# The last mixture of experts of a four-layer Flamingo kernel: rows sorted by expert, two experts per token

## The chip, the core and the metric

The kernel runs on one core of a Trainium2 chip. A core has TensorE (PE, with its weight loads PEld), VectorE (DVE), ScalarE (ACT), GpSimd (POOL) and SyncE (SP), each with its own instruction stream; they meet through semaphores. SP issues the plain transfers between DRAM and the on-chip memory SBUF; PE writes to PSUM, in eight banks of 128 x 512 f32. The metric is device time in microseconds (us) of one execution, lower is better.

## The reference

Four layers act on x of shape (4, 512, 128). Each adds a gated attention and a gated feed-forward to x, each on a layer norm of x. The feed-forward of the last layer, which the change touches, is a mixture of eight experts:

```
logits = xf @ gate_w + gate_b                     # 2048 tokens x 8 experts
top_vals, top_idx = top_k(logits, 2)
gates = softmax(logits with all but the two largest at -inf)
out = 0
for e in range(8):
    h = gelu(xf @ w1[e] + b1[e])                  # 128 -> 512
    y = h @ w2[e] + b2[e]                         # 512 -> 128
    out = out + gates[:, e:e+1] * y
x = x + tanh(g_ffn[3]) * out
```

Six of the eight gates of a token are zero. All is float32. The feed-forward of the third layer is another mixture of eight experts whose gates are all in use.

## The kernel before

Tokens are 16 row tiles of 128 (NT), in B = 4 batches of T = 4. x and its normalised form xn lie in SBUF as 128 x 16 x 128, xnT is the transposed form. LAYERS lists the parts in order; each engine runs its function of each part after the other (`layers`), so an engine's program order is the order of the parts, and a part starts when `turn_done` says that the x it needs is there.

The last part is ("moe3", 0), behind ("norm", 7). Before it runs `norm`: statistics and scaling on DVE, a power on POOL, four transposes per batch on PE, a copy to xnT on ACT. `moe3` and `moe2` share their code: `moe_sync`, `moe_tensor`, `moe_scalar` and `moe_vector` with `which` = 1 or 0. In `moe_tensor` the logits of all 16 row tiles go to bank 7 (L2183). Then a loop of four turns, two experts in a turn, goes over 8 (expert, batch) units. For each, `up` makes four matmuls of 128 x 512 columns (L2203, the weights are the stationary side), ACT applies Gelu with the bias (L2248), and `down`, one unit behind, makes 16 matmuls of 128 columns (L2215). An f32 matmul appears as two passes in the trace. On DVE `add_up` adds the bias b2 (L2319) and accumulates with the gate as a per-row factor (L2323), each expert for every token, whether its gate is zero or not. The gates come from L2283 to L2302: MAX8 and FIND_INDEX8 per row tile, a mask and a softmax. SP loads an expert's weights when PE is done with the one in its place (L2170). At the end x is updated per batch (L2337) and stored (L2478).

SP's other work: `attend_sync` loads the bias of each row tile (L468) in the first and in the third layer, four tiles ahead, and sits idle in between. `mats` holds the matrices of all layers; those of the first two layers lie in front and are not read any more when the third starts.

## Time and profile before

| | us |
|---|---|
| median of 3 runs | 2009.05 (2003.1 to 2009.08) |
| the profiled execution | 2003.72 |
| its span, first to last instruction | 2001.9 |
| from the last attention's new x to the end | 257.0 |
| mean granted TensorE clock | 0.92 |

Times in the trace are counted from the start of the span. An engine's busy time leaves out register, semaphore and DMA-issuing instructions. Matmuls are pipelined, so a busy PE is not PE at its peak. The granted clock is a share of 2.4 GHz, and 0.5 is the other level, 1.2 GHz.

### The profile page before, as it was taken

The page shows a single profiled execution, that of the slowest core. Times are in us where ns is not written, and L with a number is a line of the kernel's source. Part 1 is how long each engine was busy: PE and PEld are TensorE (multiplying, and loading weights), DVE is VectorE, ACT ScalarE, POOL GpSimd, SP SyncE. Part 2 cuts the span into 40 slices and gives each one's busy share as a digit, 9 for nine tenths or more (in the row PEclk, how much of TensorE's full clock was granted, in tenths as well). Part 3 has the DMA queues.
Part 4 walks back from the last instruction along what each step waited for, and adds up shares of the span by engine and source line. Part 5 has one row for each costly group of instructions (what it writes and reads, how often), then busy time and mean ns, then how long its engine had stood idle before and what let it go on. Part 6 is the DMA issues. An engine that isn't in the chain of part 4 may idle for free.

```text
span 2001.9 us, 34092 instructions
## 1 busy us (share of the span) xinstructions
PE 1717.9 (86%) x12914; PEld 1194.2 (60%) x12914; DVE 1072.0 (54%) x2737; ACT 925.9 (46%) x2114; POOL 465.9 (23%) x606
## 2 busy tenths in 40 slices
PE   6865275999999999997888966779999995889998
PEld 4643163777776776775456754546666663267776
DVE  6946855664664664664776748853333333232223
ACT  5854311663663663663765546622222222534442
POOL 3233011341441441443123338600000003000000
PEclk8987566999999999998999988879999997889999
DMA  6400000000000000000000013100000000000000
GB/s 238 148 1 0 0 1 0 2 1 1 1 2 1 2 2 1 1 2 1 1 1 1 1 54 107 57 32 17 16 31 16 16 0 0 22 1 21 21 21 21
DMA packets 11363, 43.21 MB, mean 22 GB/s; under 512 B 3424, under 2 KB 3552, under 8 KB 10720
## 3 DMA queue, kind: packets, MB, share of 16 engines
q1 hardware_dynamic: 11232, 41.44, 6.0%
q8 instruction: 85, 1.39, 0.3%
q14 instruction: 46, 0.38, 0.1%
HBM read 40.39 MB, written 1.05 MB: 21 GB/s over the span
## 4 chain that ended last, share of the span: by engine, by line
PE 73%; DVE 13%; ACT 5%; POOL 5%; issue 4%; DMA 0%; DVEq 0%; POOLq 0%; SPq 0%; ACTq 0%
PE psum L2215 11%; PE psum L1352 7%; PE psum L1306 7%; PE psum L1313 6%; PE psum L2196 5%; PE psum L2198 5%; PE psum L2203 5%; PE psum L1280 3%; DVE xn L238 2%; DVE junk L1138 2%; PE psum L1320 1%; POOL rstd L282 1%; PE psum L1361 1%; ACT work L624 1%; PE psum L1286 1%
## 5 line engine op out<-in xcount | busy, mean ns | idle before, releaser
L1257 POOL TENSOR_SCALAR work<-work 128x589 f32<-128x589 f32 x256 | 191.8, 763 | 390.4 <-DVE work L1462 390.4
L2215 PEld LDWEIGHTS psum<-work 128*128 128x128 f32 x2048 | 237.5, 192 | 26.8 <-issue 26.8
L1457 DVE TENSOR_SCALAR_CACHE_REDUCE work<-psum 128x589 f32<-128x589 f32 x256 | 191.0, 766 | 111.6 <-PE psum L1306 111.6
L2215 PE MATMUL psum<-work 128*128 128x128 f32 x2048 | 237.7, 275 | 0.0
L1406 ACT ACTIVATE work<-work 128x589 f32<-128x589 f32 x256 | 200.3, 790 | 50.6 <-DVE work L1457 50.1
L2244 ACT ACTIVATE work<-psum 128x512 f32<-128x512 f32 x128 | 76.5, 597 | 247.0 <-PE psum L2198 247.0
L1306 PE MATMUL psum<-work 64*128 64x384 f32 (+1 forms) x1024 | 161.9, 434 | 3.4 <-DVE work L1457 3.4
L2310 DVE TENSOR_TENSOR work<-work,psum 128x512 f32<-128x512 f32 x128 | 88.1, 688 | 133.4 <-ACT work L2244 133.0
L1352 PE MATMUL psum<-work 128*64 128x128 f32 (+1 forms) x2560 | 154.2, 275 | 0.7 <-DVE work L1468 0.4
L1352 PEld LDWEIGHTS psum<-work 128*64 128x64 f32 (+1 forms) x2560 | 138.8, 136 | 17.5 <-issue 16.1
L1414 ACT COPY work<-psum 128x512 f32<-128x512 f32 x192 | 100.1, 594 | 96.4 <-PE psum L1313 96.4
L1313 PE MATMUL psum<-ident,work 128*128 128x128 f32 x1024 | 139.2, 279 | 0.0
L2248 ACT ACTIVATE work<-psum,work 128x512 f32<-128x512 f32 x128 | 86.0, 689 | 103.4 <-PE psum L2203 101.1
L2196 PE MATMUL psum<-xnT,work 128*128 128x512 f32 x256 | 132.3, 599 | 0.7 <-DVE work L2310 0.7
L2198 PE MATMUL psum<-xnT,work 128*128 128x512 f32 x256 | 131.4, 595 | 0.0
L1306 PEld LDWEIGHTS psum<-work 64*128 64x128 f32 x1024 | 88.1, 186 | 68.1 <-issue 22.1
L1313 PEld LDWEIGHTS psum<-ident,work 128*128 128x128 f32 x1024 | 109.9, 141 | 20.1 <-issue 16.5
L2203 PE MATMUL psum<-xnT,work 128*128 128x512 f32 x256 | 116.3, 599 | 2.9 <-ACT work L2248 2.9
L325 PE MATMUL psum<-ident,xn 128*128 128x128 f32 x128 | 31.0, 390 | 91.8 <-DVEq L252 72.1
L2319 DVE TENSOR_TENSOR work<-psum,rows 128x512 f32<-128x512 f32 x32 | 22.1, 692 | 160.6 <-PE psum L2215 160.6
L2198 PEld LDWEIGHTS psum<-xnT,work 128*128 128x128 f32 x256 | 48.9, 191 | 61.8 <-issue 61.8
L859 POOL MEMSET work<- 128x2048 f32 x1 | 1.8, 1805 | 350.3 <-DVEq L2341 350.3
(362 smaller groups left out, 3010.6 us busy)
## 6 DMA issues: line engine op xcount, KB each, us to landing
work<-in_bias_dram SPq DMA_DIRECT2D x32, 616.0 KB, 3.7
work<-in_experts_dram SPq DMA_DIRECT2D x8, 768.0 KB, 4.4
work<-in_experts_dram SPq DMA_DIRECT2D x8, 514.0 KB, 3.6
mats<-in_mats_dram SPq DMA_DIRECT2D x1, 2560.0 KB, 10.7
mats<-in_mats_dram SPq DMA_DIRECT2D x1, 2048.0 KB, 11.2
rows<-in_rows_dram SPq DMA_DIRECT2D x1, 1160.0 KB, 7.8
x<-in_x_dram SPq DMA_DIRECT2D x1, 1024.0 KB, 5.7
out_dram<-x SPq DMA_DIRECT2D x4, 256.0 KB, 2.7
```

What stands on the lines that cost most here:

```text
L1257: pool.tensor_scalar(probs, probs, rec_a[:, d % T, j:j + 1], 1.0, ALU.mult, ALU.mult)\
L1306: ins_ = pe.matmul(psum[:, base + first:base + past], qT_a[at, p, t * P:t * P + P], kT_a[at, p, first:past], start=True, stop=True)
L1313: ins_ = pe.transpose(bank(to)[:, c * P:c * P + P], pr_a[:, d % T, j, c * P:c * P + P], ident[:, :])
L1352: ins_ = pe.matmul(bank(7)[DH * j:DH * j + DH, t * P:t * P + P], v_a[0:n, c, (2 * p + j) * DH:(2 * p + j) * DH + DH], probs, start=(c == 0 ...
L1406: act.activation(pr_a[:, d % T, j, :], pr_a[:, d % T, j, :], ACT.Exp, scale=-1.0, bias=nm_a[:, d % T, j:j + 1], accum_out=sums_a[:, d % T, ...
L1414: act.copy(pT_a[:, i, j, :], bank(bank_at)).then_inc(a_act_pT.sem, 1)
L1457: dve.tensor_scalar(pr_a[:, d % T, j, :], psum[:, scores_at(j)], -1.0, None, ALU.mult, ALU.min, accum_out=nm_a[:, d % T, j:j + 1]).then_in ...
L2196: pe.matmul(bank(2 * (k % 2)), wts[:, e, f * P:f * P + P], xnT[:, b * S:b * S + S], start=True, stop=True)
L2198: ins_ = pe.matmul(bank(2 * (k % 2) + 1), wts[:, e, FF + f * P:FF + f * P + P], xnT[:, b * S:b * S + S], start=True, stop=True)
L2203: ins_ = pe.matmul(bank(k % 4), wts[:, e, f * P:f * P + P], xnT[:, b * S:b * S + S], start=True, stop=True)
L2215: ins_ = pe.matmul(bank(4 + i % 2)[:, t * P:t * P + P], h_m[:, i % 2, f, t * P:t * P + P], wts[:, e, off + f * P:off + f * P + P], start=( ...
L2310: dve.tensor_tensor(h_m[:, i % 2, f, :], sg[:, k % 2, :], bank(2 * (k % 2) + 1), ALU.mult)\
```

## The change

`moe3` gets code of its own; that of `moe2` is what was shared before, with `which` = 0. For each token the two chosen experts alone are computed:

- DVE picks the two largest logits per token (`choose`) and keeps running counts per expert (`past3`); PE sums them over rows with a triangular matrix (`ranks`), so that each (token, choice) gets a place in the list of its expert (`place`). Each expert has 2048 places in a DRAM buffer `slots`. The two gates are a sigmoid of the gap of the two logits, on ACT.
- POOL sends each row of xn twice to `slots`, with its gate and its return address, by 32 indirect transfers of 128 rows of 520 bytes (`moe3_pool`). `slots` was filled by SP behind the first attention (`fill_slots`), with zeros and with return addresses of a dump area, so that places that stay empty do no harm.
- DVE makes a table (`tile_table`) for 39 tiles of 128 places: 32 full ones and 7 for the parts left over by eight experts. For each tile: the first row in `slots`, the columns of its expert's weights, the columns of its bias b2. A full 39 tiles run, whatever the numbers.
- For each tile SP loads a register from the table and fetches 128 rows; PE transposes them; DVE copies the expert's up weights (512 columns, at a column that a register gives) and the transposed rows; PE makes four up matmuls of 128 columns and three tiles later four down matmuls, whose weights are also found by a register; ACT applies Gelu in four pieces; DVE adds b2 and scales by the gate (`weigh`); POOL scatters the 128 result rows to `parts` in DRAM by their return addresses.
- At the end SP reads `parts` back in four transfers, and DVE adds each token's two rows and updates x.

All eight experts' weights (4.2 MB) are loaded into the dead front of `mats` at the start of `moe2` (`load_experts`). The loop over tiles is written out, and its table entries are read by `value_load`: one each on SP, PE and ACT and two on DVE for a tile. To stay within the number of semaphores, several of other parts are merged (`f_pe`, `f_act`, `slot_in`, `w_ready`, `s_masked`, `gates_ready`), with counts that keep the moment of each wait.

The core of the diff:

```diff
+        TILES = 2 * NT + E - 1
+        ROW = D + 2
+        UPS, HS, XS, YS = 3, 3, 8, 4
+        slots = nc.dram_tensor("slots", (SLOTS, ROW), F32, kind="Internal").ap()
+        parts = nc.dram_tensor("parts", (DUMP + SLOTS, D), F32, kind="Internal").ap()
...
+            sp.dma_start(by_row[:, :, 0:D], filler[:, :].unsqueeze(1).to_broadcast([P, SLOTS // P, D]))\
+                .then_inc(m_filled, 16)
+            sp.dma_start(by_row[:, :, D:ROW], dump_row[:, :, :]).then_inc(m_filled, 16)
...
         def moe3_sync(sp, use, done):
-            moe_sync(sp, 1, done)
+            sp.wait_ge(m_sent, 16 * 2 * NT)
+            sp.wait_ge(m_table, 1)
+            for i in range(TILES):
+                if i >= 4:
+                    sp.wait_ge(slot_in[i % 4], BIASES + 16 * (i // 4))
+                if i >= XS:
+                    sp.wait_ge(m_out[i % YS], 16 * ((i - XS) // YS + 1))
+                first = sp.value_load(table[0:1, 0, i:i + 1], min_val=0, max_val=SLOTS - P)
+                sp.dma_start(tile3[:, i % XS, :], slots[ds(first, P), :]).then_inc(slot_in[i % 4], 16)
...
+            for b in range(B):
+                pool.wait_ge(m_packed, b + 1)
+                pool.wait_ge(m_slot, b + 1)
+                for n in range(b * T, b * T + T):
+                    for k in range(2):
+                        pool.indirect_dma_start(slots, bass.IndirectOffsetOnAxis(slot3[:, n, k:k + 1], 0),
+                                                pack[:, n, k, :], None).then_inc(m_sent, 16)
+            for i in range(TILES):
+                pool.wait_ge(m_y, i + 1)
+                pool.indirect_dma_start(parts, bass.IndirectOffsetOnAxis(tile3[:, i % XS, D + 1:D + 2].bitcast(U32), 0),
+                                        y3[:, i % YS, :], None).then_inc(m_out[i % YS], 16)
...
+            def up(i):
+                pe.wait_ge(m_xT, 2 * (i + 1))
+                if i >= UPS:
+                    pe.wait_ge(m_gelu, i - UPS + 1)
+                for f in range(NF):
+                    ins_ = pe.matmul(bank(i % UPS)[:, f * P:f * P + P], w13[:, i % 3, f * P:f * P + P], xT3[:, i % 3, :],
+                                     start=True, stop=True)
+                ins_.then_inc(m_up, 1)
...
+            for i in range(TILES + 3):
+                if i < TILES:
+                    turn(i)
+                if 1 <= i <= TILES:
+                    up(i - 1)
+                if i >= 3:
+                    down(i - 3)
...
+            def take_turn(i):
+                at = dve.value_load(table[0:1, 1, i:i + 1], min_val=0, max_val=(E - 1) * W3)
+                if i >= 3:
+                    dve.wait_ge(m_up, i - 2)
+                dve.tensor_copy(w13[:, i % 3, :], mats[:, ds(at, FF)]).then_inc(m_xT, 1)
+                dve.wait_ge(m_turned, i + 1)
+                dve.tensor_copy(xT3[:, i % 3, :], bank(4 + i % 2)[:, 0:P]).then_inc(m_xT, 1)
+
+            def weigh(i):
+                at = dve.value_load(table[0:1, 2, i:i + 1], min_val=ROW_AT["L3_ffn_b2"][0],
+                                    max_val=ROW_AT["L3_ffn_b2"][0] + (E - 1) * D)
+                dve.wait_ge(m_down, i + 1)
+                if i >= YS:
+                    dve.wait_ge(m_out[i % YS], 16 * (i // YS))
+                y = y3[:, i % YS, :]
+                step(dve.tensor_tensor(y, bank((3, 7)[i % 2])[:, 0:D], rows[:, ds(at, D)], ALU.add))
+                dve.tensor_scalar(y, y, tile3[:, i % XS, D:D + 1], None, ALU.mult).then_inc(m_y, 1)
...
+            for b in range(B):
+                choose(b)
+                if b >= 1:
+                    place(b - 1)
+            place(B - 1)
+            tile_table()
+            dve.wait_ge(m_table, 1)
+            dve.wait_ge(m_weights, 16 * 4)
+            for i in range(TILES + 3):
+                if i < TILES:
+                    take_turn(i)
+                if i >= 3:
+                    weigh(i - 3)
```

Three places in the order of instructions. First DVE in the loop of the last mixture. `work` is the large SBUF buffer, `e3_y`, `m_down` and the like are semaphores, ISA and REGISTER_ALU are register operations. Before, one (expert, batch) unit:

```order
L2315 REGISTER_ALU
L2319 TENSOR_TENSOR work<-psum,rows 128x512 [waits e3_y]
L99 REGISTER_ALU
L2323 ISA [waits dve_step]
L2323 SCALAR_TENSOR_TENSOR work<-work 128x128
L2323 ISA
L2323 SCALAR_TENSOR_TENSOR work<-work 128x128
```

Now, on DVE, one tile (`take_turn`, then `weigh`):

```order
L2516 TENSOR_LOAD work
L2516 ISA x2
L2519 ISA [waits m_up]
L2519 COPY work<-mats 128x512
L2521 COPY work<-psum 128x128 [waits m_turned]
L2524 TENSOR_LOAD work
L2524 ISA x2
L2530 ISA [waits m_out3,m_down]
L2530 TENSOR_TENSOR work<-psum,rows 128x128
L2531 TENSOR_SCALAR work<-work 128x128 [waits dve_step]
```

DVE's part of a unit of 512 tokens became a part of a tile of 128 rows, with two register loads (TENSOR_LOAD) in it and two waits that hold its registers' operations.

Second POOL at the end of its program. Before, the powers of the last two norms were the last:

```order
L862 TENSOR_TENSOR work<-work,head_in_group 128x308 x3
L871 TENSOR_TENSOR work<-work,rows 77x8 [waits g_copied]
L871 TENSOR_TENSOR work<-work,rows 77x8 x63
L282 TENSOR_TENSOR rstd<-varr,expo 128x4 [waits var_ready] x8
L125 UNCONDITIONAL_BRANCH
```

Now the sends and the scatters follow them:

```order
L285 TENSOR_TENSOR rstd<-varr,expo 128x4 [waits var_ready] x8
L2341 IOTA work 128x32 [waits turn_done]
L2350 DMA slots<-work 17280x130 [waits m_packed,m_slot,m_filled,m_rows]
L2350 DMA slots<-work 17280x130 x7
L2350 DMA slots<-work 17280x130 [waits m_slot,m_packed]
L2350 DMA slots<-work 17280x130 x7
...
L2354 DMA parts<-work 21376x128 [waits m_y] x39
```

The 32 sends stand in four groups of eight, each behind the slots of its batch, and a scatter waits for its tile's result.

Third PE, one tile in the loop over tiles, where `slot_in1` says that the rows have landed:

```order
L2380 MATMUL psum<-ident,work 128x128 [waits m_xT,slot_in1]
L2387 MATMUL psum<-work 128x128 [waits m_gelu,m_xT]
L2387 MATMUL psum<-work 128x128 x3
L2392 TENSOR_LOAD work
L2392 ISA x2
L2397 ISA [waits m_y,m_gelu]
L2397 MATMUL psum<-mats,work 128x128
L2397 ISA
L2397 MATMUL psum<-mats,work 128x128
```

PE's unit of 4 wide and 16 narrow matmuls became a tile of one transpose, four up and four down matmuls (two of the four are shown), with a register load between up and down.

## Rows read from the trace of the kernel before

**Rows 1.** The page, part 1: busy us, share of span, instructions by engine.

```profile
PE 1717.9 (86%) x12914; PEld 1194.2 (60%) x12914; DVE 1072.0 (54%) x2737; ACT 925.9 (46%) x2114; POOL 465.9 (23%) x606
```

**Rows 2.** Stretches of the last feed-forward: length, busy (instructions) by engine.

```profile
core 0: us, PE busy (x) PEld busy (x) DVE busy (x) ACT busy (x) POOL busy (x), PEclk, DMA share, GB/s
1744.90:1772.90 28.00, 16.01 (x56) 11.74 (x56) 18.01 (x112) 5.93 (x9) 4.03 (x4) 0.59 0.11 39
1772.90:1996.00 223.10, 221.04 (x1272) 161.53 (x1272) 58.60 (x160) 89.09 (x130) 0.00 (x0) 1.00 0.05 14
```

**Rows 3.** Timeline, one unit of the body: start, length, engine, operation, idle before.

```profile
1780.03 3.60 PE L2203 MATMUL psum<-xnT,work 128*128 128x512 f32 x8
1780.38 0.69 DVE L2319 TENSOR_TENSOR work<-psum,rows 128x512 f32<-128x512 f32 x1 [8.25 <-PE psum L2215]
...
1781.22 1.14 DVE L2323 SCALAR_TENSOR_TENSOR work<-work 128x128 f32<-128x128 f32 x4 [0.15 <-DVE work L2319]
...
1783.47 3.73 PE L2215 MATMUL psum<-work 128*128 128x128 f32 x32
...
1787.04 3.60 PE L2203 MATMUL psum<-xnT,work 128*128 128x512 f32 x8
...
1801.41 0.35 SPq L2170 DMA_DIRECT2D work<-in_experts_dram  x1
```

**Rows 4.** Timeline of the head, DVE and PE.

```profile
1756.14 1.11 DVE L238 TENSOR_SCALAR xn<-x,mv,rstd 128x128 f32<-128x128 f32 x4 [1.12 <-POOL rstd L282]
...
1757.37 1.11 PE L325 MATMUL psum<-ident,xn 128*128 128x128 f32 x4 [1.32 <-DVEq L252]
...
1758.27 6.83 PE L2183 MATMUL psum<-mats,xnT 128*128 128x8 f32 x32
...
1765.47 1.19 DVE L2286 MAX8 work<-work 128x8 f32<-128x8 f32 x16
...
1766.77 0.16 DVE L2289 FIND_INDEX8 work<-work 128x8 uint32<-128x8 f32 x1
...
1769.00 0.23 DVE L2291 CAST work<-work 128x128 f32<-128x128 uint32 x1
...
1769.26 0.29 DVE L2294 TENSOR_TENSOR work<-pick,work 128x128 f32<-128x128 f32 x1
```

**Rows 5.** Groups of instructions from 1740 us: busy us, mean ns of one.

```profile
L2248 ACT ACT_TABLE_LOAD x4 | 5.1, 1283 | 22.2 <-PE psum L2203 22.2
...
L2337 DVE SCALAR_TENSOR_TENSOR x<-work,tg,x 128x512 f32<-128x512 f32 x4 | 2.7, 748 | 0.0
...
L946 DVE COPY work<-psum 128x512 f32<-128x512 f32 x1 | 0.7, 692 | 6.5 <-PE psum L903 6.5
...
L2235 ACT ACTIVATE work<-work 128x128 f32<-128x128 f32 x1 | 0.3, 309 | 10.2 <-DVE work L2297 10.2
```

**Rows 6.** The same for POOL over the span.

```profile
L282 POOL TENSOR_TENSOR rstd<-varr,expo 128x4 f32<-128x4 f32 x36 | 36.5, 1014 | 159.8 <-DVE varr L231 159.8
```

**Rows 7.** DMA issues: count, KB each, median us from issue to landing.

```profile
mats<-in_mats_dram SPq DMA_DIRECT2D x1, 2560.0 KB, 10.7
...
work<-in_mask_dram SPq DMA_DIRECT2D x16, 38.5 KB, 3.6
...
ctxT<-in_ctxT_dram SPq DMA_DIRECT2D x1, 154.0 KB, 2.3
```

**Rows 8.** Two stretches of 4 us, columns as in rows 2.

```profile
1232.00:1236.00 4.00, 2.70 (x62) 1.88 (x59) 3.90 (x7) 3.80 (x11) 3.35 (x3) 1.00 0.52 172
1312.00:1316.00 4.00, 1.78 (x8) 0.98 (x6) 2.51 (x14) 1.02 (x2) 1.73 (x2) 0.50 0.00 0
```

**Rows 9.** Timeline of the tail.

```profile
1996.02 2.74 DVE L2337 SCALAR_TENSOR_TENSOR x<-work,tg,x 128x512 f32<-128x512 f32 x4
```

**Rows 10.** Waits of SP: us in total, times, longest.

```profile
SPq L468 <- DVE x L2080: 1098.5, 1, 1098.5
SPq L2170 <- PE psum L2215: 457.5, 12, 70.5
```

More of the change, by code:

```diff
@@ new lines, in moe2_vector @@
+            dve.wait_ge(e_exps, 1)
+            step(dve.tensor_reduce(sm, pr, X, ALU.add))
+            step(dve.reciprocal(sm, sm))
+            step(dve.tensor_tensor(pr, pr, sm.unsqueeze(2).to_broadcast([P, n2, E]), ALU.mult))
+            both = mw["pr"].rearrange("p (n k e) -> p n k e", n=NT, e=E)
+            step(dve.tensor_tensor(cw, both[:, :, 0, :], both[:, :, 1, :], ALU.mult))
+            step(dve.tensor_reduce(sm[:, 0:NT], cw, X, ALU.add))
+            step(dve.tensor_scalar(sm[:, 0:NT], sm[:, 0:NT], 1e-9, None, ALU.add))
@@ L2304, in gate @@
+            step(dve.reciprocal(sm[:, 0:NT], sm[:, 0:NT]))
+            step(dve.tensor_tensor(cw, cw, sm[:, 0:NT].unsqueeze(2).to_broadcast([P, NT, E]), ALU.mult))
             def gate(r, i):
@@ L2324, in add_up @@
                                                     in1=acc[:, n, :], op0=ALU.mult, op1=ALU.add)
-                ins_.then_inc(s.acc.sem, 1)
-            with step.loop(E // 2, IB * which) as r:
+                ins_.then_inc(e_acc.sem, 1)
+            with step.loop(E // 2, 0) as r:
                 for i in range(IB + 1):
-                    if which == 0 and i < IB:
+                    if i < IB:
                         gate(r, i)
@@ new lines, in moe2_vector @@
+            dve.sem_inc(turn_done, 1)
+        TILES = 2 * NT + E - 1
[3 more added lines that the diff above has]
+        parts = nc.dram_tensor("parts", (DUMP + SLOTS, D), F32, kind="Internal").ap()
+        sw3 = carve({"pack": NT * 2 * ROW, "tile": XS * ROW, "xT": 3 * P, "w1": 3 * FF, "h": HS * FF, "y": YS * D, "back": NT * 2 * D,
+                     "lg": NT * E, "top": NT * E, "idx": NT * E, "idxf": NT * E, "hot": NT * 2 * E, "both": NT * E,
+                     "past": (NT + 1) * E, "at": NT * E, "mine": NT * 2 * E, "place": NT * 2, "slot": NT * 2,
+                     "gap": NT * 2, "tri": P, "base": E, "steps": NT, "upto": E * E, "count": E, "over": E * NT,
+                     "tiles": E, "sums": E * E, "ends": E, "done": TILES * E, "full": TILES * E, "which": TILES,
+                     "first": TILES, "kind": TILES, "at3": 3 * TILES, "table": 3 * TILES})
@@ new lines, in moe3_tensor, with logits, ranks, turn @@
+        def moe3_tensor(pe, use, done):
+            pe.wait_ge(turn_done, done)
+            pe.wait_ge(mats_loaded[5], 16)
+            ones = earlier[:, 1, 0:P]
+            def logits(b):
+                pe.wait_ge(xnT_ready, xnT_count(7) - B + b + 1)
+                for n in range(b * T, b * T + T):
+                    ins_ = pe.matmul(bank(2 + b)[:, n % T * E:n % T * E + E], xnT[:, n * P:n * P + P], mat("L3_ffn_gate_w", 0, E),
+                                     start=True, stop=True)
+                ins_.then_inc(m_logits, 1)
+            def ranks(b):
+                pe.wait_ge(m_hot, b + 1)
+                to = bank(6 + b % 2)[:, 0:T * E]
+                pe.matmul(to, tri3, sw3["both"][:, b * T * E:(b + 1) * T * E], start=True, stop=False)
+                pe.matmul(to, ones, sw3["past"][:, b * T * E:(b + 1) * T * E], start=False, stop=True)\
+                    .then_inc(m_ranks, 1)
+            def turn(i):
+                pe.wait_ge(slot_in[i % 4], BIASES + 16 * (i // 4 + 1))
+                if i >= 2:
+                    pe.wait_ge(m_xT, 2 * (i - 1))
+                pe.transpose(bank(4 + i % 2)[:, 0:P], tile3[:, i % XS, 0:D], ident[:, :]).then_inc(m_turned, 1)
+            def up(i):
[4 more added lines that the diff above has]
+                    ins_ = pe.matmul(bank(i % UPS)[:, f * P:f * P + P], w13[:, i % 3, f * P:f * P + P], xT3[:, i % 3, :],
+                                     start=True, stop=True)
+                ins_.then_inc(m_up, 1)
+            def down(i):
+                at = pe.value_load(table[0:1, 1, i:i + 1], min_val=0, max_val=(E - 1) * W3)
+                pe.wait_ge(m_gelu, i + 1)
+                if i >= 2:
+                    pe.wait_ge(m_y, i - 1)
+                for f in range(NF):
+                    ins_ = pe.matmul(bank((3, 7)[i % 2])[:, 0:D], h3[:, i % HS, f, :], mats[:, ds(at + (FF + f * P), P)],
+                                     start=(f == 0), stop=(f == NF - 1))
+                ins_.then_inc(m_down, 1)
+            for b in range(B):
+                logits(b)
+                if b >= 1:
+                    ranks(b - 1)
+            ranks(B - 1)
+            pe.matmul(bank(0)[0:1, 0:E], earlier[:, 1, 0:1], past3[:, NT, :], start=True, stop=True)\
+                .then_inc(m_ranks, 1)
+            pe.wait_ge(m_table, 1)
+            pe.wait_ge(m_weights, 16 * 4)
+            for i in range(TILES + 3):
[5 more added lines that the diff above has]
+                    down(i - 3)
@@ new lines, in moe3_scalar @@
+        def moe3_scalar(act, step, use, done):
+            act.wait_ge(turn_done, done)
+            act.wait_ge(m_rows, 1)
+            for b in range(B):
+                act.wait_ge(xn_ready, 7 * B + b + 1)
+                own = slice(b * T, b * T + T)
+                act.copy(pack[:, own, :, 0:D], xn[:, own, :].unsqueeze(2).to_broadcast([P, T, 2, D]))
+                act.wait_ge(m_gap, b + 1)
+                act.activation(pack[:, own, :, D], gap3[:, own, :], ACT.Sigmoid).then_inc(m_packed, 1)
+            act.wait_ge(m_table, 1)
+            act.wait_ge(m_weights, 16 * 4)
+            for i in range(TILES):
+                at = act.value_load(table[0:1, 1, i:i + 1], min_val=0, max_val=(E - 1) * W3)
+                act.wait_ge(m_up, i + 1)
+                if i >= HS:
+                    act.wait_ge(m_down, i - HS + 1)
+                for f in range(NF):
+                    ins_ = act.activation(h3[:, i % HS, f, :], bank(i % UPS)[:, f * P:f * P + P], ACT.Gelu,
+                                          bias=mats[:, ds(at + (2 * FF + f), 1)])
+                ins_.then_inc(m_gelu, 1)
```

406 lines of the change are left out of this document (221 added, 185 removed).

## The prediction

> **What bounds the kernel now.** I read the page's busy shares first, then a table of the last stage by stretches, then its timeline. The page of the profile [rows 1] says 86% PE, but that is an average over stages; what the change touches is the last one. Its stretches [rows 2] are a head of 28.0 us from the last attention's new x (1744.9) to the steady expert work, a body of 223.1 us, and a tail of 5.9 us. In the body PE is busy 221.04 of 223.10 us at a granted clock of 1.00 (the 2.4 GHz level), DVE 58.6 and ACT 89.1. One unit of the body (an expert on a batch of 512 tokens) repeats every 7.0 us [rows 3]: 8 passes of 512 columns (3.60 us) and 32 passes of 128 columns (3.73 us), two passes for each f32 matmul. ACT and DVE wait for PE. So 32 units of 7.0 us are 224 us of pure TensorE work, and three quarters of it is for experts whose gate is zero.
>
> **What is removed.** The body's matmuls, its activations and its accumulation: 1772.9 to 1996.0. The tail stays. From the head the normalisation stays; it ends on DVE at 1757.3 and on PE at 1758.5 [rows 4].
>
> **What is added, in the order in which it ends.** My sum starts at 1757.3 and follows the one chain that each piece waits for.
>
> 1. Routing on DVE. The logits of one batch are 8 of 32 passes that took 6.83 us [rows 4], 1.7 us, so the first are there at 1760.2. `choose` has 14 small operations, 4 of them MAX8, and 4 pairs MATCH/FIND: 4 of 16 MAX8 are 0.3 us (1.19 for all), 4 finds 0.6 (0.16 each), and ten more at some 0.2 us with their gaps (the cast takes 0.23 and an operation on 128 columns 0.29; these have 4 to 64) [rows 4]; 2.8 us for a batch. `place` is 4 such, 0.9 us. The first slots are out after two `choose` and one `place`, 6.5 us: 1766.7. All four batches and the 17 operations of the tile table end by about 1780 on DVE.
>
> 2. Thirty-two indirect sends on POOL, 128 rows each, one after the other. No row shows an indirect transfer. From below, SP's issue of a plain transfer of 128 rows is 0.35 us [rows 3]. From above stands a whole small transfer from issue to landing, 3.6 us for the mask's 38.5 KB [rows 7]. POOL's own software operation on 128 partitions, the power on 128x4, takes 1.01 us for four columns [rows 6] and is the nearest row, since its time is not one of columns; I take a little more, 1.3 us. 32 x 1.3 = 41.6, since 8 sends (10.4 us) outlast DVE's 3.6 us for the next batch's slots: 1808.3. The last lands 2.3 us later (154 KB in 2.3 us [rows 7]): 1810.6. SP waits for all of them (m_sent) and nothing of the experts can start earlier.
>
> 3. The first tile: a register load, an issue of 0.35, a landing of 2.3. A load of a register from a table in SBUF is in no row either. Below, a register operation that hides in the 0.15 us between dependent instructions; above, a whole small transfer, 2.3 us [rows 7]. The nearest row in which an engine fetches something for itself is ACT's table load, 1.28 us [rows 5]; I take 1.0. First tile in SBUF: 1814.3. The Trainium skill, "DMA: Bandwidth & Descriptors", section "Latency and other measured facts", gives a tensor load a floor of about 600 ns; with its figure, and the loads in turn with the work, the tiles of step 4 would be an estimated 1.8 + 1.2 = 3.0 us each and the sum 1952. No row here shows such a load.
>
> 4. Thirty-nine tiles. PE: one transpose and 16 passes of 128 columns at 0.117 us (3.73 us for 32 [rows 3]), 2.0 us, plus its waits and a load that runs partly under the four up matmuls: 2.4 to 3.1 us at the upper clock level. ACT: 4 x 0.31 us [rows 5] and a load, 2.3 to 2.6. SP: load and issue, 1.5. POOL: 1.3. DVE has the most: the copy of 512 columns 0.43 us (from the cast's 0.23 for 128 columns against 0.29 for a two-input operation, so 0.52 ns a column and 0.16 fixed [rows 4]; 0.69 if it ran like the PSUM copy [rows 5]), the copy out of PSUM 0.29, the add 0.29, the scale 0.30, some 0.5 us of semaphore gaps: 1.8 us, and **two** register loads. If the loads run in turn with the work, T = 1.8 + 2 x 1.0 = 3.8; if they run ahead under it, about 2.6. I take T = 3.3 us: 39 x 3.3 = 128.7, and 3 us for filling: 1946.0. PE then is busy 2.0 of 3.3 us, 60%; in a stretch of 4 us with 2.70 us busy, 68%, the clock was 1.00 [rows 8], so I count the upper level.
>
> 5. Out again: the last scatter 1.3 + 2.3, then four reads of 512 KB each (together 2 MB; 10.0 us, a little under the 10.7 of 2,560 KB in one [rows 7]), one add and one update of 0.69 and 0.75 us [rows 5], and the output's 3.1 us after the last x, as in the tail now (1998.76 to 2001.9 [rows 9]): 1946.0 + 3.6 + 10.0 + 1.5 + 3.1 = **1964.2**, against a span of 2001.9: 37.7 us less.
>
> **What costs nothing, and its cover.** The fill of 17,280 slots (8.8 MB, and as many 8-byte writes) is issued by SP behind the last bias load of the first attention; the next transfer SP issues there waits 1098.5 us [rows 10]. Without that cover it would be some 37 us at 240 GB/s for the large part. The 4.2 MB of weights are issued behind the two loads that the first MoE starts with, and SP then waits up to 70.5 us for PE before its next load there [rows 10]; without that cover 17 us. Instruction fetches share the queues during both; 0 to 5 us. The merged semaphores keep each wait's moment: 0. The new setup operations fall into POOL's idle time before its first copy: 0. POOL's last power of the last normalisation stands before its sends in program order and is over before DVE's last scaling starts at 1756.14 [rows 4]: 0.
>
> **A rule against it.** The scatter and the sends are made by POOL while DVE copies. The rows show POOL's power at a mean of 1.01 us in 36 cases, with DVE at work beside it [rows 6], which says nothing of transfers. The Trainium skill, "SBUF — State Buffer", section "SBUF: two separate sides", says that a transfer issued from GpSimd is held up while VectorE runs an SBUF-to-SBUF f32 copy, about 620 ns alone and 3,100 ns beside one. By its longer figure 32 sends would be an estimated 99 us instead of 41.6. It is a rival below, priced from rows.
>
> **Rivals.** Each time is the span that comes out with the forecast's other terms.
>
> - *Loads run ahead of the engines' work.* T falls to 2.4, where PE's passes bound it, 39 x 0.9 = 35 us less, and with sends at 1.0 us another 10: 1919. For it: register arithmetic before the add's dependent operation hides in 0.15 us today [rows 3]. Against: that arithmetic reads no memory.
> - *The two loads of a tile on DVE take the place of PE as the bound, on the slower side.* Place: `take_turn` and `weigh`. With the loads in series T = 1.8 + 2L; the whole gain is used up at T = 3.3 + 37.7/39 = 4.27, that is from L = 1.23 us on. At L = 1.6, T = 4.8: 1964 + 58 = 2022; at the upper bound 2.3, T = 6.4 and 2085. For it: ACT's table load takes 1.28 us. Against: it needs the loads not to overlap at all.
> - *POOL held up by DVE's copies* (the rule's effect). At the row's 3.6 us a send, 32 sends take 115 us instead of 42, the last scatter 2.3 more, and a tile can't be under 3.6: 1964 + 76 + 12 = 2052. It decides from 1.3 + 37.7/33 = 2.4 us a send. By the Trainium skill's figure on the page named above it would be an estimated 2023.
> - *The clock stays at 1.2 GHz in the tiles.* Passes of half the speed make 2 x 2.0 = 4.0 us of a tile, with waits and load T = 4.2 to 5.2: 1999 to 2038. For it: in a stretch with 1.78 of 4 us busy the clock was 0.50 [rows 8]. Against: at that clock PE would be busy nearly all the time, and the stretch with 2.70 us busy was granted 1.00.
> - *It doesn't do what it says:* only if the number of tiles followed the data. The loops run 39 tiles whatever the router picks, against 128 (16 row tiles x 8 experts) now, so no.
>
> **How the numbers follow.** The forecast (1945 to 1995) has 0.43, the fast rival with what lies between (1900 to 1945) 0.23, a near miss within 6 us of today 0.06, DVE's loads 0.15, POOL held up 0.08, the low clock 0.05. Faster than by 0.3% (about what a measurement of this kernel can tell from no change) is 0.43 + 0.23 = 0.66, same 0.06, slower 0.28. The profiled execution took 2003.72 us, 1.8 more than its span, and lies at the low end of the runs (2003.1 to 2009.08, median 2009.05). 1964.2 + 1.8 = 1966.0; two of three runs lie 5 us higher, so I put 1968. Its own range, from the ends of T (2.6 to 3.8), is 1938 to 1988; the range that should hold 8 in 10 reaches over most of the fast case and half of the slow ones: 1915 to 2035.
>
> **What would show it.** Right: POOL's sends start near 1767, cost about 1.3 us each and end near 1808; the first transpose of a tile near 1815; tiles every 3.3 us with DVE the busiest in sequence and PE at 1.00; everything before 1757 unchanged within a few us. Wrong: sends that are 2.4 us or more apart, tiles over 4.3 us apart, a clock of 0.5 in the tiles, or a stage before 1745 that grew (fetches beside the fill).

## The result, and the profile after

The changed kernel takes **1920.32 us** (median of 4 runs, 1919.17 to 1922.1), the kernel before beside it 2006.89 us (2003.1 to 2009.08): a ratio of 0.957, interval 0.956 to 0.9585, some 87 us less. The profiled execution took 1919.17 us with a span of 1917.4, against 2003.72 and 2001.9 before. The forecast said 1968, and 38 us less in the span, where 84.5 were measured: the direction was right, the size less than half.

Part 1 of the page after, which answers [rows 1]:

```profile
PE 1582.8 (83%) x12315; PEld 1115.6 (58%) x12315; DVE 1074.7 (56%) x2804; ACT 884.0 (46%) x2145; POOL 534.9 (28%) x681
```

The last feed-forward by stretches, which answers [rows 2]: head, sends, the wait for the first tile, the 39 tiles, the tail. Columns: stretch, length, busy time (instructions) of the engines, granted clock, DMA share, GB/s.

```profile
1749.40:1772.40 23.00, 12.29 (x53) 10.93 (x54) 17.31 (x117) 5.58 (x9) 4.22 (x5) 0.50 0.00 1
1772.40:1813.00 40.60, 3.06 (x14) 2.66 (x14) 11.01 (x64) 1.36 (x3) 31.11 (x32) 0.50 0.15 51
1813.00:1817.20 4.20, 0.01 (x1) 0.04 (x1) 0.00 (x0) 0.00 (x0) 0.00 (x0) 0.50 0.11 32
1817.20:1902.30 85.10, 82.19 (x663) 78.50 (x663) 47.45 (x155) 45.77 (x157) 36.48 (x38) 0.96 0.23 60
1902.30:1917.40 15.10, 0.00 (x0) 0.00 (x0) 5.50 (x8) 0.00 (x0) 0.96 (x1) 0.60 0.60 217
```

The 223.1 us of expert work are now 85.1 us, and TensorE is busy 82.19 of them; the forecast had it at 60%. The price is 45 us in which TensorE is busy for 3 (second and third line), and a tail of 15.1 us instead of 5.9.

The timeline of the sends and of the first tile (start, length, engine, line, operation, idle time before it and its releaser):

```profile
1772.42 1.24 POOL L2350 DMA_INDIRECT slots<-work  x1 [11.68 <-DVE work L2482]
1773.95 0.96 POOL L2350 DMA_INDIRECT slots<-work  x1 [0.30 <-issue]
...
1812.01 0.96 POOL L2350 DMA_INDIRECT slots<-work  x1 [0.30 <-issue]
1815.27 4.76 SPq L2332 DMA_DIRECT2D work<-slots  x5
...
1817.19 0.45 PE L2380 MATMUL psum<-ident,work 128*128 128x128 f32 x1 [37.91 <-DMA work<-slots]
```

A send holds GpSimd for 0.96 us and 0.30 us pass before the next: one every 1.27 us. One tile in the steady part, VectorE and TensorE (it answers [rows 3]):

```profile
1857.40 0.43 DVE L2519 COPY work<-mats 128x512 f32 x1 [0.46 <-PE psum L2387]
1857.74 0.28 DVE L2521 COPY work<-psum 128x128 f32<-128x128 f32 x1
...
1857.93 0.27 PE L2380 MATMUL psum<-ident,work 128*128 128x128 f32 x1
...
1858.08 1.16 PE L2387 MATMUL psum<-work 128*128 128x128 f32 x8
1858.26 0.29 DVE L2530 TENSOR_TENSOR work<-psum,rows 128x128 f32<-128x128 f32 x1 [0.24 <-PE psum L2397]
1858.59 0.29 DVE L2531 TENSOR_SCALAR work<-work 128x128 f32<-128x128 f32 x1
...
1859.40 0.43 DVE L2519 COPY work<-mats 128x512 f32 x1 [0.53 <-PE psum L2387]
```

Copy to copy 2.00 us. From the first scatter (1825.94) to the last (1902.51) are 38 tiles in 76.57 us: **2.015 us a tile**, where the forecast took 3.3. VectorE's four operations take 0.34, 0.28, 0.33 and 0.29 us from start to start; the rest of its tile are two gaps, 0.5 us before the copy of the weights and 0.24 us before the add. Each stands where a register load is.

Against the forecast, piece by piece, from the end of the last normalisation on VectorE (1757.3 before, 1761.7 after) to the end of the span:

| piece | forecast, us | measured, us | difference |
|---|---|---|---|
| to the first send | 9.4 | 10.7 | +1.3 |
| 32 sends | 41.6 | 40.6 | -1.0 |
| landing, first read, first turn | 6.0 | 4.2 | -1.8 |
| 39 tiles with filling | 131.7 | 85.0 | -46.7 |
| scatter, reads back, adds, output | 18.2 | 15.2 | -3.0 |
| sum | 206.9 | 155.7 | -51.2 |
| everything ahead of it | 1757.3 | 1761.7 | +4.4 |

The error is the tile. The experiments ask what sets it, and then look at the two terms that were near and at the rivals.

### The profile page after: what moved, and what is told of

Same layout as the page of the kernel before. It is cut to its first block, busy times and chain, and to the rows that moved or that the text cites. A ratio compares the mean times of both kernels' runs of the same rounds, so it can differ in the third digit from the quotient of the medians.

```text
span 1917.4 us, 33801 instructions
## 1 busy us (share of the span) xinstructions
PE 1582.8 (83%) x12315; PEld 1115.6 (58%) x12315; DVE 1074.7 (56%) x2804; ACT 884.0 (46%) x2145; POOL 534.9 (28%) x681
## 4 chain that ended last, share of the span: by engine, by line
PE 69%; DVE 14%; POOL 6%; ACT 5%; issue 5%; DMA 1%; DVEq 0%; SPq 0%; POOLq 0%; ACTq 0%
PE psum L1351 8%; PE psum L1305 8%; PE psum L1312 6%; PE psum L2188 6%; PE psum L2177 6%; PE psum L2179 6%; PE psum L1279 3%; DVE xn L241 2%; PE psum L2387 2%; DVE junk L1137 2%; PE psum L2397 2%; PE psum L579 2%; ACT work L628 2%; PE psum L1319 2%; PE psum L1360 2%
## 5 line engine op out<-in xcount | busy, mean ns | idle before, releaser
L2177 PE MATMUL psum<-xnT,work 128*128 128x512 f32 x256 | 132.3, 599 | 0.7 <-DVE work L2243 0.7
L2179 PE MATMUL psum<-xnT,work 128*128 128x512 f32 x256 | 131.3, 595 | 0.0
L2188 PEld LDWEIGHTS psum<-work 128*128 128x128 f32 x1024 | 118.7, 192 | 13.4 <-issue 13.4
L2188 PE MATMUL psum<-work 128*128 128x128 f32 x1024 | 118.8, 275 | 0.0
L1569 POOL TENSOR_TENSOR work<-work 128x1024 f32<-128x1024 f32 x24 | 45.3, 1897 | 139.5 <-DVE work L2039 139.5
L328 PEld LDWEIGHTS psum<-ident,xn 128*128 128x128 f32 x128 | 20.3, 195 | 104.9 <-issue 60.1
L285 POOL TENSOR_TENSOR rstd<-varr,expo 128x4 f32<-128x4 f32 x36 | 36.5, 1015 | 159.8 <-DVE varr L234 159.8
## 6 DMA issues: line engine op xcount, KB each, us to landing
slots<-filler SPq DMA_DIRECT2D x1, 8640.0 KB, 55.5
```

Of the source, the lines that this page charges most:

```text
L2177: pe.matmul(bank(2 * (k % 2)), wts[:, e, f * P:f * P + P], xnT[:, b * S:b * S + S], start=True, stop=True)
L2179: pe.matmul(bank(2 * (k % 2) + 1), wts[:, e, FF + f * P:FF + f * P + P], xnT[:, b * S:b * S + S], start=True, stop=True).then_inc(e_pre.se ...
L2188: ins_ = pe.matmul(bank(4 + i % 2)[:, t * P:t * P + P], h_m[:, i % 2, f, t * P:t * P + P], wts[:, e, 2 * FF + f * P:2 * FF + f * P + P], s ...
```

## Experiments

A time a tile is, in all of these, the distance from the first scatter to the last over 38. A time without a range beside it is that of one execution.

**What a register load costs.** `dve_loads_4` and `dve_loads_8` make VectorE's two loads of a tile twice and four times.

```
 def take_turn(i):
-    at = dve.value_load(table[0:1, 1, i:i + 1], ...)
+    for _ in range(4):          # 2 in dve_loads_4; in weigh the same
+        at = dve.value_load(table[0:1, 1, i:i + 1], ...)
```

> Each of VectorE's two register loads of a tile is made twice, four loads a tile instead of two; all else as in the changed kernel, whose tiles come every 2.03 us with TensorE busy nearly all of it. VectorE's own four operations take 1.2 us of a tile from start to start, and 0.85 us are left. Theory 1 (the loads stand in line on VectorE, about 0.4 us each, and fit into the time in which VectorE waits for TensorE): four loads make 1.2 + 4 x 0.4 = 2.8 us a tile, some 30 us more in all. Theory 2 (a load runs under the operations queued ahead of it and costs nothing there): tiles stay at 2.0 to 2.1 us. What the forecast assumed (1.0 us each, half in line) would give 3.8 us or more.

> Each of VectorE's two register loads of a tile is made four times, eight a tile. Here VectorE must be the bound under theory 1, and the step from four loads to eight gives the price of one. Theory 1 (0.4 us each, in line): 1.2 + 8 x 0.4 = 4.4 us a tile, about 92 us more than the changed kernel. Theory 2 (hidden): at most 2.6 us a tile. The forecast's 1.0 us each would give 6 to 9 us a tile.

Measured: 1961.58 us with 3.09 us a tile, and 2059.17 us with 5.52 us a tile. Four loads more cost 2.43 us, **0.61 us a load, in line**. VectorE's timeline with eight:

```profile
1868.67 0.43 DVE L2520 COPY work<-mats 128x512 f32 x1 [2.33 <-issue]
1869.01 0.28 DVE L2522 COPY work<-psum 128x128 f32<-128x128 f32 x1
1871.34 0.29 DVE L2532 TENSOR_TENSOR work<-psum,rows 128x128 f32<-128x128 f32 x1 [2.05 <-issue]
```

Ahead of the copy the gap is 0.46, 1.06 and 2.33 us for one, two and four loads, ahead of the add 0.23, 0.84 and 2.05: 0.6 each, less 0.15 or 0.4 us that the first hides under the operation before it. The Trainium skill, "DMA: Bandwidth & Descriptors", section "Latency and other measured facts", gives such a load a floor of about 600 ns; the trace agrees. Theory 1 was right in kind and its 0.4 us too low; theory 2 is out.

**TensorE's load.** `pe_loads_3` makes the load ahead of the down passes three times, in the same way.

> TensorE's one register load of a tile (ahead of the down passes) is made three times. Theory 1 for TensorE (its queue hides loads behind the eight up passes that were issued before, 1.06 us): three loads of 0.4 us are 1.2 us, so the tile goes from 2.03 to about 2.1 to 2.3 us. Rival (the load stands in line with the passes, and the 2.03 us hold one already): two more make 2.03 + 0.8 = 2.8 us, 31 us in all.

Measured: 1949.24 us, 2.90 us a tile. TensorE's timeline:

```profile
1867.71 1.06 PE L2387 MATMUL psum<-work 128*128 128x128 f32 x8
1869.54 1.15 PE L2398 MATMUL psum<-mats,work 128*128 x8 [0.77 <-issue]
```

Three loads of 0.61 us are 1.83, and 0.77 of that shows: 1.06 us is hidden, just the up passes that stand in the queue ahead. So the one load of the changed kernel costs TensorE nothing. Both numbers I gave are missed: the mechanism is the first's, but at 0.61 us a load its cover is used up.

**Which engine.** `down_half` leaves out half of the down passes; `down_half_fixed` takes VectorE's loads away besides; `dve_fixed` takes only these away.

```
-    for f in range(NF):         # down_half, down_half_fixed
+    for f in range(NF // 2):
         ins_ = pe.matmul(... h3[:, i % HS, f, :], mats[:, ds(at + (FF + f * P), P)], ...)
-    at = dve.value_load(...)    # dve_fixed, down_half_fixed, in take_turn and weigh
+    at = 0                      # in weigh: the first expert's bias
```

> Leaves out half of the down passes: the two last of four blocks of the hidden layer are not multiplied with the second weights. TensorE's own work of a tile falls from 2.03 to about 1.5 us. If TensorE alone is the bound, and the loads on the other engines are hidden in their waits with room to spare, tiles come every 1.5 to 1.6 us, 17 to 20 us less in all. If VectorE stands right behind it (1.2 us of work and two loads of 0.4 us in line), the tile falls only to about 2.0 us and the loop by less than 3 us.

> Half of the down passes left out as in the run before, and VectorE takes the first expert's weights and bias for every tile, without a register load. With the loads in place that kernel's tiles came every 1.96 us. Theory 1 (there VectorE was the bound, 1.23 us of operations and two loads of 0.61 us of which 0.68 us showed): without the loads tiles come every 1.5 to 1.6 us, TensorE's own time for 12 passes and a turn, 15 to 18 us less. Rival (another engine or the buffers bound it, ScalarE's 1.14 us with a load, GpSimd's 1.27 us a scatter, or SyncE's reads): the tile stays above 1.8 us.

> VectorE takes the first expert's weights and bias for every tile, with no register load; all passes of TensorE are there. Theory (TensorE's 2.03 us a tile are the bound by themselves, and VectorE with 1.95 us stands just behind): tiles stay at 1.99 to 2.03 us, and the loop from the first turn to the last scatter shrinks from 85.3 us by 0 to 3 us, the few waits of TensorE for VectorE. Rival, by the step of the forecast (VectorE and its loads set the tile): tiles at 1.4 us or less, 25 us less.

Measured: `down_half` 1925.68 us, 1.945 us a tile (its stages ahead were 9.4 us late; the loop alone, from first turn to last scatter, went from 85.3 to 82.2 us). `down_half_fixed` 1906.86 us, mostly 1.45 us a tile, with 8 waits (6.6 us in all) for tiles still being read; with them it is 1.70 us, and its loop of 72.6 us is 9.6 shorter than that of `down_half`, not the 15 to 18 that I expected. `dve_fixed` 1914.46 us, 1.876 us a tile. TensorE in `dve_fixed`:

```profile
1867.32 0.27 PE L2380 MATMUL psum<-ident,work 128*128 128x128 f32 x1
1867.42 1.06 PE L2387 MATMUL psum<-work 128*128 128x128 f32 x8
1868.32 1.06 PE L2397 MATMUL psum<-mats,work 128*128 x8
1869.21 0.27 PE L2380 MATMUL psum<-ident,work 128*128 128x128 f32 x1
```

Here it never waits, and a tile is 1.89 us: TensorE's own time. In the changed kernel the up passes start 0.15 us behind the transpose instead of 0.10 and take 1.16 us instead of 1.06. So VectorE's loads hold the tile at 2.0, not TensorE alone, and half of TensorE's down passes can go with hardly a gain. The 1.99 to 2.03 us that I expected of `dve_fixed` are missed.

**A sum or a ring.** If VectorE's sum, 1.23 us of operations and 0.7 of loads, set the tile, one load less would bring 1.89 us. `one_load` keeps the expert's number in a register from `take_turn` to `weigh` (it stands on `three_shorter`, told below).

```
+    kind = kinds[i] = dve.value_load(table[0:1, 2, i:i + 1], min_val=0, max_val=E - 1)
     dve.tensor_copy(w13[:, i % 3, :], mats[:, ds(kind * W3, FF)])
 ...
-    at = dve.value_load(table[0:1, 2, i:i + 1], ...)      # weigh
+    at = kinds[i] * D + ROW_AT["L3_ffn_b2"][0]
```

> The three edits with 27 matmuls, and one register load a tile on VectorE instead of two: the third row of the table holds the expert's number, it is loaded in take_turn, kept in its register for the three tiles until weigh, and multiplied there and here to the two addresses. Theory (TensorE's 1.89 us a tile without VectorE's loads and VectorE's 1.95 us with two of them stand so close that the tile takes 2.01 us; a load less on VectorE, 0.23 us of showing time, leaves TensorE alone): tiles every 1.88 to 1.93 us, the loop from first turn to last scatter 79 to 81 us instead of 83.5, the time 1905 at 1904 to 1907. Rival (the register arithmetic costs on VectorE what the load did): tiles stay at 2.0 us and the time at 1909 to 1911.

Measured: 1913.72 us (1912.15 to 1915.32), ratio 0.954, and 1.986 us a tile against 2.008 in `three_shorter`: next to nothing. The theory fell, and the rival's cause is out too, since nothing stands in the load's old place but a wait for the down passes. The trace of `one_load`:

```profile
1866.31 0.61 PE L2398 MATMUL psum<-mats,work 128*128 x4
...
1867.09 0.29 DVE L2534 TENSOR_TENSOR work<-psum,rows 128x128 f32<-128x128 f32 x1 [0.28 <-PE psum L2398]
1867.41 0.29 DVE L2535 TENSOR_SCALAR work<-work 128x128 f32<-128x128 f32 x1
...
1868.18 0.43 DVE L2524 COPY work<-mats 128x512 f32 x1 [0.48 <-PE psum L2388]
1868.52 0.28 DVE L2526 COPY work<-psum 128x128 f32<-128x128 f32 x1
...
1868.86 1.16 PE L2388 MATMUL psum<-work 128*128 128x128 f32 x8
...
1869.85 1.06 PE L2398 MATMUL psum<-mats,work 128*128 x8
```

Read in order of time: down passes end (1866.92), add, scale, the load (0.48, put down to the up passes, which had ended), copy of the weights, copy out of PSUM (ends 1868.80), up passes at 1868.86, down passes, which end at 1870.91. That is a **ring**: in the order of the two engines these last down passes are those of the tile two further on, so 3.99 us are two tiles, 1.99 each. The up passes take 1.16 us here too, 0.1 more than in `dve_fixed`, which is the distance from 1.89 to 1.99. The load in `weigh` is not on it; it lay in VectorE's wait for the down passes. `deeper` gives the ring one tile more room, `deeper_one_load` does so with one load (both with 12 buffers for tiles instead of 8, on `three_shorter`).

```
     for i in range(TILES + 4):          # TensorE
         turn(i)
-        up(i - 1); down(i - 3)
+        up(i - 2); down(i - 4)
     for i in range(TILES + 4):          # VectorE
         take_turn(i)
-        weigh(i - 3)
+        weigh(i - 4)
```

> The three edits with 27 matmuls, and the tiles of TensorE and VectorE staggered by one more: TensorE turns tile i, multiplies up for tile i - 2 and down for i - 4, VectorE weighs i - 4 (12 buffers for tiles that are read instead of 8); both loads stay. Theory (a ring sets the tile: down passes, weighing, load, two copies, up passes, 3.98 us for two tiles; with room for a third tile it binds no longer): the tile falls from 2.01 to VectorE's sum of 1.95 us or a little less, the loop from 83.5 to 80 to 83 us, which includes one tile more to fill. Rival (it is VectorE's sum that binds already): 2.0 us.

> The same with one register load a tile on VectorE. Theory (ring): neither the ring nor VectorE's 1.73 us binds, TensorE's own 1.89 us remain, TensorE shows no waits for VectorE, and the loop takes 78 to 80 us, 4 to 5 us less than with the old stagger; the time is 1905 to 1909, given that the stages ahead shift by some us from run to run. Rival (no ring; something else, such as reads of tiles or ScalarE, sets 1.99): 1.99 us a tile as with one load and the old stagger.

Measured: 1.920 us a tile with two loads (1.96 in the steady part, where VectorE's gaps are its loads), 1.857 with one (1.89 in the steady part), and loops of 82.3 and 79.9 us against 83.5. The 12 buffers came with the wider stagger, but they are not what freed it: in `one_load`, with 8, no engine waits for the read of a tile between 1830 and 1885 us. In `deeper_one_load` TensorE is busy without a gap:

```profile
1836.00:1886.00 50.00, 50.00 (x451) 50.00 (x450) 31.75 (x106) 30.44 (x107) 25.56 (x27) 1.00 0.24 67
```

So three limits lie within 0.1 us of one another: the ring 1.99, VectorE's sum 1.95, TensorE 1.89. The total times, 1914.17 us (1911.58 to 1921.31) and 1911.26 us (1910.24 to 1911.89), can't show 3 us: their ratios, 0.956 and 0.953, have intervals of 0.954 to 0.959 and 0.952 to 0.955, because the stages ahead move by more (below).

**GpSimd held up by VectorE's copies.** The rival never came, with 1.27 us a send. `copies_beside` and `copies_no_pause` put f32 copies of 128x512 on VectorE beside the sends.

```
     tile_table()
+    for k in range(80):                 # 64 in copies_beside
+        ...                             # wait for copy k - 4 (copies_beside: for all, at every eighth)
+        step.mark(dve.tensor_copy(<one of 8 places in back>, <xn of the first batch>))
```

> After the tile table VectorE copies 128x512 of f32 from one place in SBUF to another, 64 times, some 28 to 32 us, while GpSimd makes its last 22 or so sends; the copied data is not used. Theory 1 (VectorE's copies do not hold up GpSimd's transfers): the sends stay 1.27 us apart and the first tile is read at the same distance from the last normalisation as in the changed kernel; the time grows by less than 2 us. Theory 2 (the Trainium skill, SBUF — State Buffer, section SBUF: two separate sides): each send beside a copy is stretched, by its figures to some 3.1 us; 22 sends would then take some 40 us more, or, as the copies end after 30 us, up to 20 us more.

> As the run with 64 copies, but 80 of them with no pause between: each waits only for the copy four places back. There the copies stopped at every eighth, one send took 3.26 us and ended with a group of eight copies, and the others 1.07 to 1.19 us. Theory 1 (the Trainium skill's rule: a send can't write while VectorE copies from SBUF to SBUF, and the pauses let it through): with no pause sends beside the copies take 3 us or more each, or stand still until the copies end after some 28 us; the first tile comes 15 to 28 us later. Theory 2 (copies slow a send a little and no more): sends of 1.0 to 1.2 us, the first tile at most 5 us later.

Measured: 1925.23 us, and the way from the last normalisation to the first tile 4.6 us longer; 1943.71 us, and 26.3 us longer. The timeline of `copies_no_pause`:

```profile
1783.28 0.96 POOL L2350 DMA_INDIRECT slots<-work  x1 [0.30 <-issue]
...
1784.54 27.38 POOL L2350 DMA_INDIRECT slots<-work  x1 [0.30 <-issue]
...
1784.92 26.87 DVE L2544 COPY work<-xn 128x512 f32<-128x512 f32 x80
```

That of `copies_beside`:

```profile
1785.94 3.26 POOL L2350 DMA_INDIRECT slots<-work  x1 [0.30 <-issue]
...
1786.32 7.07 DVE L2542 COPY work<-xn 128x512 f32<-128x512 f32 x20
1789.51 1.19 POOL L2350 DMA_INDIRECT slots<-work  x1 [0.30 <-issue]
```

Without pauses one send stood for the whole run of copies and was done 0.13 us after the last. With a pause at every eighth copy one send took 3.26 us and ended with the first eight copies; the 14 others took 1.07 to 1.19, which together makes the 4.6 us, between my two theories. The rule of the Trainium skill, "SBUF — State Buffer", section "SBUF: two separate sides", is borne out by these two held sends, and for them the page's model (blocked until VectorE's operation ends) fits better than the factor I took from it: they stood until the unbroken run of copies ended. But the send from 1789.51 to 1790.70 lies wholly inside the second eight (the next pause is at 1791.9) and was not held; what decides that is not shown. In the changed kernel VectorE makes no such run beside a send, and its single copies of the weights do not lengthen a scatter: all 39 take 0.956 to 0.962 us, though the one at 1855.04 has such a copy (1855.32 to 1855.75) inside it.

**The head and what lies ahead.** `fill_later` issues the fill when the first feed-forward is done (`sp.wait_ge(turn_done, 9)` ahead of `fill_slots`). `three` adds `place(b)` right behind `choose(b)`, and 32 unused matmuls of 128x512 on the waiting TensorE; `three_shorter` has 27.

```
     choose(b)
-    if b >= 1:
-        place(b - 1)
+    place(b)
 ...
     pe.wait_ge(m_weights, 16 * 4)
+    for _ in range(27):                 # 32 in three
+        pe.matmul(bank(1), ident[:, :], xnT[:, 0:S], start=True, stop=True)
```

> The fill of the slots is issued when the first feed-forward is done (near 180 us) instead of right behind the bias loads (88 us). In five profiled runs with the fill at its old place the end of the first attention fell at 114.5 to 122.5 us, against 114.4 in the kernel before. Theory 1 (instruction fetches stand behind the fill's packets, and the first attention and feed-forward fetch much code): the first attention ends at 114.4 to 115.1 us, the last normalisation starts 2 to 4 us earlier, and the time is 1915 to 1919 us. Rival (the shifts are there in any execution, fill or not): the time stays at 1920 and the end of the first attention varies as before.

> Three small edits together, each seen in a stretch of its own: the fill later as in the run before; the slots of a batch placed right behind its choice (first send 2.0 us earlier, near 8.8 us behind the last normalisation's end instead of 10.7); and 32 matmuls of 128x512 on TensorE while it waits for the sends, so that the first tiles meet the upper clock (the tile loop takes 82 us instead of 85). If all three hold: 1911 to 1915 us, a ratio to the kernel before of 0.952 to 0.955. If the waiting TensorE was not what slowed the first tiles, or the matmuls end late and delay the first tile: 1915 to 1922.

> The three edits of the run before, with 27 matmuls on the waiting TensorE instead of 32. There they took 29.6 us and ended 3.3 us after the first tile could have been turned. Theory: 27 take some 25 us, end about 1 us before the first tile is there, and the first turn comes 5.2 us behind the last send again; the tile loop keeps its 82.3 us. Time: 1917.5 - 3.3 = 1914, at 1912 to 1916. Rival (the earlier sends gave nothing, since the reads of the first tile hang on something else): 1917 as before.

Measured: `fill_later` 1918.67 us (1913.34 to 1920.31), ratio 0.957; `three` 1917.48 (1916.13 to 1919.16), 0.957; **`three_shorter` 1909.82 us (1909.07 to 1911.01), ratio 0.952, interval 0.950 to 0.954**, which lies below that of the changed kernel and below the 1912 to 1916 that I expected. The first send comes 9.9 us behind the start of the last scaling of the normalisation instead of 11.8, as expected. In `three` the matmuls ended 3.3 us too late and ate the gain; with 27 the first turn is 5.2 us behind the last send again. The tile loops by stretches, first the changed kernel, then `three_shorter`:

```profile
1817.20:1824.00 6.80, 6.08 (x30) 5.79 (x31) 2.45 (x7) 3.32 (x9) 0.00 (x0) 0.54 0.27 59
1824.00:1902.30 78.30, 76.10 (x636) 72.72 (x634) 45.00 (x148) 42.46 (x149) 36.48 (x38) 1.00 0.22 61
```

```profile
1809.00:1894.00 85.00, 79.97 (x663) 76.07 (x663) 47.23 (x155) 45.54 (x157) 37.12 (x39) 1.00 0.23 62
```

After 40 us with hardly a matmul TensorE ran the first tiles mostly at 1.2 GHz (0.54); kept busy, it starts them at 2.4 GHz, and the loop takes 83.5 us instead of 85.3 (82.3 in `three`).

Not all of that gain belongs to the three edits. Of the 9.0 us between the spans of the two profiled executions (1917.4 and 1908.4) the way from the last normalisation to the first turn gives 2.1 and the loop 1.8, of which the tail takes 0.3 back; 5.3 lie ahead of the last normalisation (below).

As to the 4.4 us ahead in the changed kernel: 3.7 of them are there when the first attention ends. The fill is issued at 87.8 us, while that attention still runs. TensorE in the changed kernel, inside 48 passes of one kind, while the fill fills the DMA queues:

```profile
100.88 1.29 PE L579 MATMUL psum<-work 128*32 128x128 f32 x38
104.37 0.62 PE L579 MATMUL psum<-work 128*32 128x128 f32 x10 [2.21 <-issue]
```

In `fill_later` the 48 passes run through in 1.52 us. In nine profiles with the fill at its first place the first attention ends at 114.5 to 122.5 us (mean 117.4), in six with it later at 114.4 to 115.8 (115.1), before at 114.4. That the stop is a fetch of instructions behind the fill is argued, not shown; the page lists these fetches in queues of their own (q8 and q14) on the same DMA engines, not in the fill's.

Most of what else moves ahead of the last normalisation stands in one stage, the routed feed-forward of the first layer, between its first and its last update of x (L1178). First `three_shorter`, then the changed kernel, the same 134 passes of TensorE:

```profile
273.60:304.40 30.80, 22.73 (x134) 19.91 (x132) 14.63 (x40) 6.13 (x21) 4.66 (x8) 0.83 0.00 1
275.60:310.60 35.00, 26.95 (x134) 23.63 (x133) 14.66 (x39) 6.14 (x21) 4.68 (x8) 0.65 0.00 0
```

The granted clock differs, and with it the stage is 4.2 us shorter. In `fill_later` it was 0.54 and the stage took 38.2 us, which ate most of the 3.7 us that the later fill had given at the first attention's end. From the last power on GpSimd in the normalisation behind this stage to the last power of the last normalisation all 16 profiles take 1427.8 to 1430.1 us. Why the clock differs there is not shown.

## Why the prediction was wrong, by its steps

1. **Routing: right.** First slots at 1771.4 us, or 1767.0 less the 4.4 us by which all was late; the forecast said 1766.7. The table was done at 1784.6 (1780 and 4.4). The first send starts 1.0 us behind the slots, which the forecast had at nothing.
2. **Sends: right.** 1.27 us each (forecast 1.3), 40.6 us in series, landing 2.3 us. GpSimd's power on four columns was a good neighbour, but the 0.3 us laid on top of its 1.01 had no row behind it: that it came out so near was luck.
3. **First tile: near**, 1.8 us early.
4. **Tiles: the step that failed.** T was taken as 3.3 us and measured 2.015; 39 x 1.285 = 50 us, less 3.5 us of a longer filling, is the 46.7 us of the table. Two terms were too large. VectorE's work was put at 1.8 us and is 1.23: the two copies and the adds overlap at their ends (a copy of 0.43 us is followed after 0.34), and the 0.5 us of gaps between dependent operations is not there. The loads were put at 1.0 us each and 1.5 us in the tile; one is 0.61, and two show 0.7, of which the ring holds 0.48. That VectorE had the most in sequence was right; but at 1.95 us VectorE stands only 0.06 above TensorE's 1.89, and a ring through both stands above it, which the forecast did not have. The upper clock was right too, though TensorE was busy nearly all the time and not 60% of it. The case that the forecast argued from is `dve_loads_4`: between 1840 and 1930 us TensorE was busy 60.9 of 90 us at a clock of 1.00. In `dve_loads_8`, at 5.5 us a tile, the clock was 0.66 between 1840 and 2030 us.
5. **Out again: near**, 15.2 us for 18.2; the four reads landed in 5.7 us at the median, not 10.

Of what was to cost nothing, the weights and the merged semaphores show no cost: from the power behind the routed feed-forward of the first layer to the last one, the kernel before took 1428.9 us and the changed one 1429.0. The fill cost 2 to 3 us on average in the first attention (0 to 5 was said); its large part landed 55.5 us after its issue, where 37 was said.

Two sums of the prediction don't come out. With 1.8 + 2L a load of 1.6 us makes T 5.0 and not 4.8, and the rival's span 2030; and T = 2.6 makes 1941 from 1968, not 1938. The measured 1920 lies below 1938 too, so the whole range of T, 2.6 to 3.8, was set too high.

The rivals. *Loads run ahead* gave a span of 1919, and 1917.4 came, but by another sum and so by luck: its sends at 1.0 us (they stayed at 1.27) and its T of 2.4 (2.015) make up for much of each other. Loads do not run ahead on VectorE; on TensorE they do, as far as passes stand in the queue. *Two loads in series* had the kind right, but needs 1.23 us a load to eat the gain, twice the measured price. *GpSimd held up* can be made to happen, but nothing in the changed kernel set it off. *The clock stays low* was true for 6.8 us.

## What to carry to other kernels

When a new loop's period is forecast, add up each engine from start-to-start times (not lengths and gaps), and then follow the ring of dependences round the engines and divide it by the tiles it spans: here all three came within 0.1 us, and taking a load off one engine gained nothing until the ring had room. An operation that no trace shows deserves a wide bound on the period it repeats in: 0.4 us a load were 30 us. And look at what an engine does before a serial stretch ends, since work at 1.2 GHz after an idle stretch and a late first link of a chain are cheap to mend. Before a gain of a few us is put down to an edit, lay the stages of the two traces side by side: nearly half of what `three_shorter` gained on the changed kernel stood in a stage whose code no edit touched.

## What the runs showed of the hardware

- A register load from SBUF takes 0.61 us, in line on VectorE but for 0.15 to 0.4 us; TensorE hid 1.06 us of loads under eight queued passes.
- An indirect send of 128 rows on GpSimd takes 0.96 us and 0.30 us to the next, whether the rows are 520 bytes (sends) or 512 (scatters, mean 960 ns), and one stood still for 27.38 us beside an unbroken run of f32 copies from SBUF to SBUF. Other sends ran beside such copies in 1.07 to 1.19 us.
- Beside a large fill of DRAM TensorE stood 2.21 us in the middle of equal passes that share no data with it; with the fill elsewhere they ran through in 1.52 us. That the fill is the cause is likely, not shown.
- The same 134 passes of TensorE and the work around them took 30.8 us at a granted clock of 0.83 and 35.0 at 0.65, in programs that do not differ there.
